# Node phases of a four-layer graph network cut into chunks of 16 columns and merged, and more PSUM buffers and long scans in its last layer

## The chip, the cores and the metric

One Trainium2 chip, one of its cores. The metric is the device time of one execution, in microseconds (us); less is better.

## The reference

Four graph layers are applied one after the other to the same 12500 nodes of 32 features, over 200000 edges (`dst` is sorted, `src` is not). Each layer works on `h = relu(layernorm(x))` and is added to `x`:

```python
x = x + L0(h, src, dst)        # attention, one head; sums over dst
x = x + L1(h, edge_index)      # attention, 4 heads; sums over src, mean of heads, bias
x = x + L2(h, src, dst, ...)   # tensor product with a small network; sums over dst
x = x + L3(h, edge_index)      # two products with batch norm over edges; sums over src
# L3:
ef = concatenate([x[row], x[col]], axis=-1)
h = relu(batch_norm(ef @ W1 + b1, gamma1, beta1))
h = relu(batch_norm(h @ W2 + b2, gamma2, beta2))
out = segment_sum(h, row, num_segments=n)
```

Everything is float32.

## The kernel before, in words

Nodes lie on the chip as 128 partitions of 98 columns (`NC_`), 32 features each: `K.X` holds x, `K.H` holds h. Edges are 128 partitions of 1568 columns (`EC`) in sorted order. A sum over the edges of a node is a running sum along the edge columns (a scan with a factor `keep` that is 0 where a new node begins); the rows of running sums go to DRAM (`rowsS`), and a node's sum is the row of its last edge. The other way, a node's row is given to its edges by scattering it to the place of its first edge (`fill`) and scanning.

The program is a chain of phases. At the end of each (lines 75 to 80, and the end of its block) every engine meets the others at a barrier, and POOL executes a DRAIN before it. Within a phase each engine has its own written order, and semaphores hold them together. Around the change:

- **mend_and_read** (lines 825 to 878): adds the sum carried over from earlier partitions to one row per partition (a small chain over PE and DVE, one gather of 128 rows, one scatter back, lines 871 and 873). Then POOL issues 98 indirect DMAs (line 876), each of which gathers one column of 128 rows into the tile R, and waits for all of them.
- **node1** (line 2351), **node2** (line 2415), **node3** (line 2491), **finish** (line 2550): arithmetic of all 98 columns at once. It divides by the weights' sum or masks, adds to X, makes the layernorm (lines 602 to 629) and multiplies by a small matrix in blocks of 4 columns: PE transposes and multiplies, ACT copies, DVE takes the result (lines 2312 to 2348; in node2 lines 2446 to 2480).
- **put_starts** (lines 881 to 901): POOL issues 98 indirect DMAs (line 896) that scatter one column each, and one gather (line 899); SP stores the same tile as a table. In the second layer its work stands in **prepare_network** (line 1330, scatters in line 1418), beside small transfers of weights and the normalising of the edge vectors `nv` on DVE (lines 1392 to 1398).

The layers call these in order: mend_and_read, node1, put_starts; mend_and_read, node2, prepare_network; mend_and_read, node3, put_starts; and at the end mend_and_read, finish. I call them node stages one to four. No phase begins before all of the one ahead is done.

- **second_product**, phase y (line 2055): 14 chunks of 112 edge columns, 7 groups of 16 in each. Per group PE makes 4 transposes (line 2105), ACT applies scale, shift and relu (2124), PE multiplies (2112), DVE adds the bias and writes yT (2149), ACT squares with an accumulated sum (2129). Per chunk DVE makes the sum of yT (2151) and of the squares (2153), and POOL issues the store of the chunk when both are done (2166). PSUM tiles `pt` and `py` and the tile `rT` have two buffers each, and in each chunk PE and ACT begin and end their pipeline anew.
- **last_sums**, phase r (line 2220): 14 chunks again. ACT applies relu to a whole chunk (2244), PE transposes back (2258), DVE copies out of PSUM (2275), and then scans each of the 32 features in an instruction of its own of 112 columns (2278). POOL issues the store (2293). `pt` has two buffers, so PE stands still while DVE scans.

Of the kernel before, what the change touches and what calls it, by code (L numbers as in the profile page):

```python
# [26 lines left out]
P = 128  # L27
# [798 lines left out]

def mend_and_read(nc, K, name, O, rows, W, ends, op, out):
# [500 lines left out]


def prepare_network(nc, K, wall, sel, unit, gain, O, tile, fill, table, init):  # L1330

    c0 = math.sqrt(2.0) / math.sqrt(10.0) / 4.0
    r32 = math.sqrt(1.5)
    with phase(nc, "prep") as ph:  # L1340

        a = ph.sb("a", [32, 3, KH, MOUT])
        b = ph.sb("b", [48, 2, KH, MOUT])
        ao = ph.sb("ao", [32, 3, MOUT, KH])
        bo = ph.sb("bo", [48, MOUT, KH])
        cc = ph.sb("cc", [32, 1])
        s_z, s_in, s_own, s_done, s_out, s_sel = (ph.sem(x) for x in ("z", "in", "own", "done", "out", "sel"))
        W2 = K.in_W2.rearrange("k (i u w) -> i u k w", i=7, u=MUL)
        sq = ph.sb("sq", [P, EC, 3])
        ln, zero = ph.sb("ln", [P, EC]), ph.sb("zero", [P, 1])  # L1350
        u_in, u_own, u_a, u_b = (ph.sem(x) for x in ("u_in", "u_own", "u_a", "u_b"))
        s_put, s_tab, s_init = ph.sem("put"), ph.sem("tab"), ph.sem("init")
        with nc.Block() as block:

            @block.sync
            def _(sp):
                sp.dma_start(table.rearrange("(p c) w -> p (c w)", p=P), tile.rearrange("p c w -> p (c w)")).then_inc(s_tab, 16)
                sp.dma_start(unit.rearrange("p c w -> p (c w)"), K.vec.rearrange("(p c) -> p c", p=P)).then_inc(u_in, 16)
                sp.dma_start(gain, K.nrm.rearrange("(p c) -> p c", p=P)).then_inc(u_in, 16)
                for r, parts in enumerate(((0, 2, 4), (1, 3, 6))):  # L1360
                    for n, i in enumerate(parts):
                        sp.dma_start(a[16 * r:16 * r + 16, n, :, :], W2[i]).then_inc(s_in, 16)
                for r in range(3):
                    for n, i in enumerate((5, 6)):
                        sp.dma_start(b[16 * r:16 * r + 16, n, :, :], W2[i]).then_inc(s_in, 16)
                sp.wait_ge(s_z, 1)
                sp.wait_ge(s_done, 1)
                rows = lambda t: t.rearrange("p w k -> p (w k)")
                for at, slot, t in ((0, 0, ao[:, 0, :, :]), (0, 1, ao[:, 1, :, :]), (96, 0, ao[:, 2, :, :]),
                                    (32, 0, bo[0:16]), (48, 1, bo[16:32]), (64, 0, bo[32:48])):  # L1370
                    sp.dma_start(wall[at:at + t.shape[0], slot, :], rows(t)).then_inc(s_out, 16)
                for w in range(MOUT):
                    sp.dma_start(wall[80:90, 1, w * KH:(w + 1) * KH], K.in_W1).then_inc(s_out, 16)
                sp.wait_ge(s_out, 16 * 14)

            @block.vector
            def _(v):
                st = Steps(v, s_own)
                v.memset(wall[:], 0.0).then_inc(s_z, 1)
                st.step(v.memset(cc[:], r32 * PW_V * c0))  # L1380
                st.step(v.memset(cc[0:16, :], PW_V * c0))
                v.wait_ge(s_in, 16 * 12)
                st.did(v.tensor_scalar(ao[:, 0:2, :, :], a[:, 0:2, :, :].rearrange("p n k w -> p n w k"), PW_S * c0, None, ALU.mult))
                st.did(v.tensor_scalar(ao[:, 2, :, :], a[:, 2, :, :].rearrange("p k w -> p w k"), cc[:, 0:1], None, ALU.mult))
                st.did(v.tensor_scalar(b[:, 0, :, :], b[:, 0, :, :], INV_SQRT3 * PW_V * c0, None, ALU.mult))
                st.step(v.tensor_scalar(b[:, 1, :, :], b[:, 1, :, :], r32 / 3 * PW_V * c0, None, ALU.mult))
                st.step(v.tensor_tensor(bo[:], b[:, 0, :, :].rearrange("p k w -> p w k"), b[:, 1, :, :].rearrange("p k w -> p w k"), ALU.subtract))
                v.sem_inc(s_done, 1)
                ut = Steps(v, u_own)
                ut.did(v.memset(zero[:], 0.0))  # L1390
                v.wait_ge(u_in, 32)
                ut.step(v.tensor_tensor(sq[:], unit, unit, ALU.mult))
                ut.step(v.tensor_reduce(ln[:], sq[:], AX.X, ALU.add))
                v.sem_inc(u_a, 1)
                ut.did(v.tensor_scalar(gain, gain, TANH_GAIN, None, ALU.mult))
                v.wait_ge(u_b, 1)
                ut.step(v.reciprocal(ln[:], ln[:]))
                ut.step(v.tensor_tensor(unit, unit, ln[:].unsqueeze(2).to_broadcast([P, EC, 3]), ALU.mult))

            @block.scalar  # L1400
            def _(act):
                act.wait_ge(u_a, 1)
                act.activation(ln[:], ln[:], ACT.Sqrt, bias=zero[:, 0:1]).then_inc(u_b, 1)

            @block.gpsimd
            def _(g):
                g.memset(sel[:], 1.0).then_inc(s_sel, 1)
                for r in range(2):
                    g.wait_ge(s_sel, r + 1)
                    sign = 1 - 2 * r  # L1410
                    for n in range(2):
                        ins = g.affine_select(out=sel[:, n, :], in_=sel[:, n, :], compare_op=ALU.is_gt, fill=0.0,
                                              base=(1 if r == 0 else KH) + sign * n * MOUT * KH,
                                              pattern=[[-sign * KH, 32]], channel_multiplier=sign)
                    ins.then_inc(s_sel, 1)
                g.wait_ge(s_sel, 3)
                for c in range(NC_):
                    g.indirect_dma_start(fill, bass.IndirectOffsetOnAxis(ap=O.fill_i[:, c:c + 1], axis=0),
                                         tile[:, c, :], None).then_inc(s_put, 16)
                g.wait_ge(s_tab, 16)  # L1420
                g.indirect_dma_start(init, None, table, bass.IndirectOffsetOnAxis(ap=O.first_i[:], axis=0)).then_inc(s_init, 16)
                g.wait_ge(s_put, 16 * NC_)
                g.wait_ge(s_init, 16)
# [634 lines left out]
def second_product(nc, K, z, coef, out, sums):  # L2058


    G7, NCH = CB // 16, EC // CB
    with phase(nc, "y") as ph:
        zi = [ph.sb(f"zi{k}", [P, CB, D]) for k in range(2)]
        rT = [ph.sb(f"rT{k}", [P, 512]) for k in range(2)]
# [4 lines left out]
        part = ph.sb("part", [P, 2, 2 * G7])  # L2069
        pt = [ph.ps(f"pt{k}", [P, 512]) for k in range(2)]  # L2070
        py = [ph.ps(f"py{k}", [P, 512]) for k in range(2)]
        s_in, s_used, s_y, s_out, s_free = ([ph.sem(f"{x}{k}") for k in range(2)] for x in ("in", "used", "y", "out", "free"))
        s_z, s_w, s_t, s_r, s_p, s_e, s_q, s_own, s_sum = (ph.sem(x) for x in ("z", "w", "t", "r", "p", "e", "q", "own", "sum"))
        pairs = NCH // 2
        with nc.Block() as block:

            @block.sync
            def _(sp):
                sp.wait_ge(s_z, 1)
                for c in range(4):  # L2080
                    sp.dma_start(m2[c * D:(c + 1) * D, c * D:(c + 1) * D], K.in_M2).then_inc(s_w, 16)
                    sp.dma_start(b2[c * D:(c + 1) * D, :], K.in_b2.unsqueeze(1)).then_inc(s_w, 16)
                with sp.Fori(0, pairs) as i:
                    for k in range(2):
                        t = i * 2 + k
                        sp.wait_ge(s_used[k], i + 1)
# [4 lines left out]
            def _(pe):  # L2091
                pe.wait_ge(s_w, 128)
                for k in range(2):
                    pe.sem_inc(s_used[k], 1)
                with pe.Fori(0, pairs) as i:
                    for k in range(2):
                        zf = zi[k][:].rearrange("p c w -> p (c w)")
                        pe.wait_ge(s_in[k], 16 * i + 16)
                        for g in range(G7 + 1):
                            if g < G7:  # L2100
                                n = i * (2 * G7) + k * G7 + g
# [118 lines left out]
def last_sums(nc, K, O, yT, coef, out):  # L2220

    G7, NCH = CB // 16, EC // CB
    with phase(nc, "r") as ph:
# [6 lines left out]
        with nc.Block() as block:  # L2230
# [16 lines left out]
            def _(pe):  # L2247
                for k in range(2):
                    pe.sem_inc(s_used[k], 1)
# [466 lines left out]
```

## Time and profile before

| | us |
|---|---|
| runs: median of 3 (lowest, highest) | 11822.39 (11820.95, 11822.52) |
| profiled execution, its own time | 11807.24 |
| its span, first to last instruction | 11805.6 |
| POOL busy in the span | 7862.9 (67%) |
| DVE busy | 6594.2 (56%) |
| PE busy | 4278.4 (36%) |
| ACT busy | 2705.1 (23%) |

The span is a chain of phases, so shares over the whole say little: a phase is read by its own window, and what counts in it is the engine that is never idle there. Indirect DMAs stand as instructions of POOL, since POOL makes their descriptors; the data moves after that.

### The profile page before, as it was taken

The page shows a single profiled execution, that of the slowest core. Times are in us where ns is not written, and L with a number is a line of the kernel's source. Part 1 is how long each engine was busy: PE and PEld are TensorE (multiplying, and loading weights), DVE is VectorE, ACT ScalarE, POOL GpSimd, SP SyncE. Part 2 cuts the span into 40 slices and gives each one's busy share as a digit, 9 for nine tenths or more (in the row PEclk, how much of TensorE's full clock was granted, in tenths as well). Part 3 has the DMA queues.
Part 4 walks back from the last instruction along what each step waited for, and adds up shares of the span by engine and source line. Part 5 has one row for each costly group of instructions (what it writes and reads, how often), then busy time and mean ns, then how long its engine had stood idle before and what let it go on. Part 6 is the DMA issues. An engine that isn't in the chain of part 4 may idle for free. (4 is left out here: it accounts for less than half of the span.)

```text
span 11805.6 us, 100299 instructions
## 1 busy us (share of the span) xinstructions
PE 4278.4 (36%) x23132; PEld 2355.3 (20%) x23132; DVE 6594.2 (56%) x15724; ACT 2705.1 (23%) x5376; POOL 7862.9 (67%) x7705
## 2 busy tenths in 40 slices
PE   3556770001333333100029999999300000001741
PEld 2445550001222222100023333333100000000221
DVE  7998880243555555289428999999411111111764
ACT  0002220140111111037306666666200000000230
POOL 4777777575777777759747777777467777775003
PEclk9999999999999999999999999999655555555975
DMA  6524442151222222336412222222001111111752
GB/s 251 159 29 105 112 106 27 48 147 44 66 64 64 67 65 66 125 117 238 139 28 37 41 38 41 41 38 41 16 25 26 27 26 26 26 27 68 274 200 95
DMA packets 803515, 938.47 MB, mean 79 GB/s; under 512 B 578623, under 2 KB 692599, under 8 KB 777497
## 3 DMA queue, kind: packets, MB, share of 16 engines
q1 hardware_dynamic: 530438, 499.32, 14.4%
q0 software_dynamic: 236544, 178.09, 7.2%
q10 hardware_dynamic: 36336, 259.29, 5.8%
q14 instruction: 177, 1.44, 0.1%
q8 instruction: 20, 0.33, 0.0%
HBM read 509.11 MB, written 438.97 MB: 80 GB/s over the span
## 5 line engine op out<-in xcount | busy, mean ns | idle before, releaser
L505 POOL DMA_INDIRECT net_g_st<-tab,net_g_ix x1568 | 1651.7, 1053 | 521.5 <-issue 498.5
L505 POOL DMA_INDIRECT sort_g_st<-table_rows,sort_g_ix x1568 | 1479.9, 944 | 635.9 <-issue 510.1
L1178 POOL DMA_INDIRECT perm<-pm_buf,pm_ix x1568 | 1520.8, 970 | 526.3 <-issue 496.5
L1235 POOL DMA_INDIRECT perm<-pm_buf,pm_ix x1568 | 1502.5, 958 | 516.9 <-issue 495.7
L1569 DVE TENSOR_TENSOR net_pr<-net_pp,net_hk 128x1024 f32<-128x1024 f32 x1176 | 1411.4, 1213 | 188.0 <-PE net_pp L1675 117.0
L1220 DVE TENSOR_TENSOR_SCAN pm_buf<-keep_d,pm_buf,pm_in 128x28 f32<-128x28 f32 x1792 | 327.0, 260 | 1621.8 <-DMA pm_ix<-pos_i 1621.4
L452 PE MATMUL pm_rk_look<-pm_rk_run_sb,pm_rk_oh_hi_t 98*128 98x128 f32 x1568 | 571.2, 488 | 1183.9 <-DVE pm_rk_before L409 1168.7
L1675 PE MATMUL net_pp<-net_fT,wall 32*128 32x512 f32 x4704 | 900.4, 646 | 29.2 <-DVE net_pr L1569 27.1
L1979 PE MATMUL z_p<-z_zz,z_one 128*1 128x448 f32 x2 | 1.7, 928 | 2293.0 <-DVEq L1936 2293.0
L1684 PE MATMUL net_py<-net_pr,sel 128*32 128x512 f32 x4704 | 765.6, 613 | 0.7 <-ACT net_o L1825 0.7
L452 PEld LDWEIGHTS pm_rk_look<-pm_rk_run_sb,pm_rk_oh_hi_t 98*128 98x128 f32 x1568 | 411.2, 323 | 1264.6 <-DVE pm_rk_before L409 1262.9
L1037 POOL TENSOR_TENSOR ws_acc<-ws_in,l_vals 128x896 f32<-128x896 f32 x224 | 564.0, 2551 | 127.1 <-DMA ws_in<-perm 127.1
L472 ACT COPY pm_rk_run_sb<-run 98x128 f32<-98x128 f32 x784 | 208.6, 266 | 1893.8 <-PE run L449 1556.8
L1971 ACT ACTIVATE z_sq<-z_b 128x3584 f32<-128x3584 f32 x14 | 44.7, 3193 | 2479.9 <-DVEq L1951 2479.9
L452 PE MATMUL sort_rk_look<-sort_rk_run_sb,sort_rk_oh_hi_t 98*128 98x128 f32 x1568 | 566.1, 486 | 92.1 <-DVE sort_rk_before L409 75.5
L1060 DVE TENSOR_TENSOR_SCAN ws_acc<-ws_keep,ws_acc 128x957 f32<-128x957 f32 x280 | 583.9, 2135 | 3.8
L472 ACT COPY sort_rk_run_sb<-run 98x128 f32<-98x128 f32 x784 | 208.7, 266 | 1461.1 <-issue 1010.9
L1078 ACT COPY ws_row<-ws_acc 128x924 f32<-128x924 f32 (+1 forms) x112 | 492.9, 4401 | 219.7 <-DVEq L1062 214.4
L1143 DVE CAST pm_ix<-pos 128x28 int32 (+1 forms) x56 | 11.0, 196 | 841.9 <-DMA pm_in<-fill_d 841.6
L1979 PEld LDWEIGHTS z_p<-z_zz,z_one 128*1 128x1 f32 x2 | 0.1, 82 | 2293.4 <-DVEq L1936 2293.4
L1675 PE MATMUL net_px<-net_fT,wall 32*128 32x512 f32 x784 | 450.0, 654 | 1.9 <-ACT net_fT L1800 1.9
L452 PEld LDWEIGHTS sort_rk_look<-sort_rk_run_sb,sort_rk_oh_hi_t 98*128 98x128 f32 x1568 | 413.5, 324 | 155.3 <-DVE sort_rk_before L409 150.9
(450 smaller groups left out, 11920.2 us busy)
## 6 DMA issues: line engine op xcount, KB each, us to landing
rowsS<-ws_row SPq DMA_DIRECT2D x56, 1848.0 KB
fill_d<-sort_zero ACTq DMA_DIRECT2D x17, 3136.0 KB
sort_rk_krow<-key_rows ACTq DMA_DIRECT2D x56, 896.0 KB
pm_rk_krow<-key_rows ACTq DMA_DIRECT2D x56, 896.0 KB
perm<-pm_buf,pm_ix POOLq DMA_INDIRECT x3136
unpack_in<-perm SPq DMA_DIRECT2D x8, 3626.0 KB
ws_in<-perm SPq DMA_DIRECT2D x56, 518.0 KB
fill_s<-sort_zero ACTq DMA_DIRECT2D x9, 3136.0 KB
```

What stands on the lines that cost most here:

```text
L452: mm = pe.matmul(S.look[j % 2][:], S.oh_hi_t[k][:, j * P:(j + 1) * P], S.run_sb[j % 2][:], start=True, stop=True)
L472: act.copy(S.run_sb[j % 2][:], K.run[:]).then_inc(S.s_copied, 1)
L505: g.indirect_dma_start(S.st[k][:, j, :], None, S.table, bass.IndirectOffsetOnAxis(ap=S.ix[k][:, j:j + 1], axis=0)).then_inc(S.s_rows[k], 16)
L1037: g.tensor_tensor(acc[j][:, h * D:(h + 1) * D, 1:], inp[k][:, :, 0:D].rearrange("p c d -> p d c"), ex[:, h, bass.ds(t * CH, CH)].unsqueeze ...
L1060: st.did(v.tensor_tensor_scan(x, keep[k][:].rearrange("p f c -> p (f c)"), x, 0.0, ALU.mult, ALU.add))
L1078: act.copy(row[k][:], acc[j][:, :, 1:].rearrange("p f c -> p c f")).then_inc(s_row[k], 1)
L1178: g.indirect_dma_start(out, bass.IndirectOffsetOnAxis(ap=ix[k][:, j:j + 1], axis=0), buf[k][:, j, :], None).then_inc(s_put[k], 16)
L1220: st.did(v.tensor_tensor_scan(buf[k][:, :, c], O.keep[:, bass.ds(col, SG)], inp[k][:, :, c], buf[1 - k][:, SG - 1, c:c + 1], ALU.mult, ALU ...
L1235: g.indirect_dma_start(out, bass.IndirectOffsetOnAxis(ap=ix[k][:, j:j + 1], axis=0), buf[k][:, j, :], None).then_inc(s_put[k], 16)
L1569: v.tensor_tensor(pr[x][j][:], pp[j][:], hk[x][:].unsqueeze(1).to_broadcast([P, 2, BE]), ALU.mult).then_inc(s_pr, 1)
L1675: return pe.matmul(to, wall[32 * g:32 * g + 32, slot, :], fT[x][32 * g:32 * g + 32, :], start=True, stop=True)
L1684: mm = pe.matmul(py[32 * g:32 * g + 32, :], sel[:, n // 4, :], pr[x][j // 2][:, j % 2, :], start=n < 4, stop=n >= 2)
```

## The change: what it does

A chunk is 16 columns of nodes (`NCHUNKS`: six of 16 and one of 2). Each node stage becomes one phase. NodeRows holds what mend_and_read did, Starts what put_starts did, NodeNorm the layernorm of a chunk. POOL issues the mend, all 98 gathers, and then, chunk by chunk, the 98 scatters; DVE, ACT and PE work on a chunk as soon as its own semaphore counts its gathers. `finish` stores X chunk by chunk. All of prepare_network's other work goes into node2's phase (its DVE work behind the last chunk). The put_starts of the tile tA, later in the third layer, stays as it is. Of the three node functions node3 is shown; node1 and node2 have the same form.

```diff
+class NodeRows:
+    def gpsimd(self, g):
+        S, O = self, self.O
...
+        g.wait_ge(S.s_back, 16)
+        for q, (a, b) in enumerate(NCHUNKS):
+            for c in range(a, b):
+                g.indirect_dma_start(S.out[:, c, :], None, S.rows,
+                                     bass.IndirectOffsetOnAxis(ap=O.last_i[:, c:c + 1], axis=0)).then_inc(S.s_out[q], 16)
+    def arrived(self, eng, q):
+        a, b = NCHUNKS[q]
+        eng.wait_ge(self.s_out[q], 16 * (b - a))
+class Starts:
+    def sync(self, sp):
+        sp.wait_ge(S.s_done, len(NCHUNKS))
+        sp.dma_start(S.table.rearrange("(p c) w -> p (c w)", p=P), S.tile.rearrange("p c w -> p (c w)")).then_inc(S.s_tab, 16)
+    def gpsimd(self, g):
+        for q, (a, b) in enumerate(NCHUNKS):
+            g.wait_ge(S.s_done, q + 1)
+            for c in range(a, b):
+                g.indirect_dma_start(S.fill, bass.IndirectOffsetOnAxis(ap=S.O.fill_i[:, c:c + 1], axis=0),
+                                     S.tile[:, c, :], None).then_inc(S.s_put, 16)
+        g.wait_ge(S.s_tab, 16)
+        g.indirect_dma_start(S.init, None, S.table, bass.IndirectOffsetOnAxis(ap=S.O.first_i[:], axis=0)).then_inc(S.s_init, 16)
...
+def node3(nc, K, rows, R, fill, table, init):
...
+            @block.gpsimd
+            def _(g):
+                NR.gpsimd(g)
+                T.gpsimd(g)
...
+                NR.vector(v)
+                v.wait_ge(s_w, 144)
+                for q in range(len(NCHUNKS)):
+                    NR.arrived(v, q)
+                    add_sums(v, st, K, K.o_d, R, q)
+                    LN.vector(v, st, q)
+                    v.sem_inc(bp.s_h, 1)
+                    bp.vector(v, q)
+                    v.wait_ge(s_h, bp.blocks(q)[-1] + 1)
+                    v.sem_inc(T.s_done, 1)
```

In second_product `rT`, `pt` and `py` get four buffers. PE makes the transposes two groups ahead and ACT the relu three groups ahead, across the borders of chunks; POOL's store waits for DVE's bias additions alone; the accumulated squares go straight into `sums`, so DVE's small sum of them falls away.

```diff
-                                mm.then_inc(s_t, 1)
...
+                transposes(0, 0)
+                transposes(0, 1)
+                with pe.Fori(0, pairs - 1) as i:
+                    for n in range(G14):
+                        transposes(*later(i, n + 2))
+                        product(i, n)
...
+                    for n in range(G14):
+                        relu(*later(i, n + 3))
+                        square(i, n)
...
-                        st.step(v.tensor_reduce(sums[:, 0, bass.ds((i * 2 + k) * G7, 1)], yT[k][:], AX.X, ALU.add))
-                        v.wait_ge(s_q, i * (2 * G7) + (k + 1) * G7 + 2)
-                        st.step(v.tensor_reduce(sums[:, 1, bass.ds((i * 2 + k) * G7, 1)], part[:, 1, k * G7:(k + 1) * G7], AX.X, ALU.add))
+                        v.sem_inc(s_y[k], 1)
+                        st.step(v.tensor_reduce(sums[:, 0, bass.ds((i * 2 + k) * G7, 1)], yT[k][:], AX.X, ALU.add))
                         v.sem_inc(s_y[k], 1)
...
-                        g_.wait_ge(s_y[k], 2 * i + 2)
+                        g_.wait_ge(s_y[k], 2 * i + 1)
```

last_sums works on 28 halves of 56 columns, with four buffers of the load and of `acc`. `acc` is now features by columns with one place ahead for the value carried in, so one scan runs over 16 features: 912 elements with `keep` spread in PSUM by ACT (`turn` and `wide_keep` below are ACT's; DVE's `turn` is the same with `parts[:2]`). DVE and ACT turn two of the four `pt` tiles each (16 columns; the last has 8); POOL turns the scanned tile back into rows, and SP loads and stores.

```diff
+                def turn(i, j):
...
+                    for g, c, w in parts[2:]:
+                        act.wait_ge(s_t, n * 4 + g + 1)
+                        act.copy(acc[j][:, :, 1 + c:1 + c + w], pt[g][:, 0:w * D].rearrange("p (c f) -> p f c", f=D)).then_inc(s_ca, 1)
+                def wide_keep(i, j):
...
+                    for h in range(2):
+                        act.wait_ge(s_acc, 2 * n + h + 1)
+                        act.copy(keep[h][:, :, 1:], O.keep[:, bass.ds(n * HB, HB)].unsqueeze(1).to_broadcast([P, D // 2, HB])).then_inc(s_keep, 1)
...
-                        for c in range(D):
-                            st.did(v.tensor_tensor_scan(acc[k][:, :, c], O.keep[:, bass.ds((i * 2 + k) * CB, CB)], acc[k][:, :, c],
-                                                        acc[1 - k][:, CB - 1, c:c + 1], ALU.mult, ALU.add))
+                    for h in range(2):
+                        v.wait_ge(s_keep, 2 * n + h + 1)
+                        st.step(v.tensor_tensor(acc[j][:, f, 0], acc[j - 1][:, f, HB], keep[h][:, :, 0], ALU.add))
+                        v.tensor_tensor_scan(x, keep[h][:].rearrange("p f c -> p (f c)"), x, 0.0, ALU.mult, ALU.add).then_inc(s_acc, 1)
...
+                        g_.wait_ge(s_acc, 2 * (i * NBUF + j) + 4)
+                        g_.wait_ge(s_out[j % 2], 16 * (i * 2 + j // 2) + 16)
+                        g_.tensor_copy(row[j % 2][:], acc[j][:, :, 1:].rearrange("p f c -> p c f")).then_inc(s_row, 1)
```

## Rows read from the trace of the kernel before

**Rows 1.** Windows: us, busy PE, PEld, DVE, ACT, POOL, clock, DMA share, GB/s.
```profile
2525.90:2857.80 331.90, 17.46 (x78) 15.04 (x78) 40.88 (x80) 8.26 (x27) 191.57 (x199) 1.00 0.09 16
...
5755.90:6146.60 390.70, 63.30 (x303) 61.96 (x303) 78.41 (x67) 17.70 (x28) 199.41 (x204) 1.00 0.13 35
...
8392.00:8715.10 323.10, 20.20 (x78) 13.07 (x78) 39.78 (x66) 8.26 (x27) 189.27 (x199) 0.53 0.07 15
...
11652.00:11805.60 153.60, 1.00 (x3) 0.60 (x3) 7.70 (x6) 0.00 (x0) 94.53 (x100) 0.50 0.10 21
...
11121.30:11371.20 249.90, 156.78 (x588) 84.01 (x588) 129.23 (x127) 134.74 (x294) 7.52 (x14) 0.89 0.52 206
...
11381.70:11652.00 270.30, 83.64 (x392) 63.87 (x392) 222.19 (x548) 47.27 (x14) 7.43 (x14) 0.60 0.49 190
```

**Rows 2.** Groups by line, POOL alone, first node stage (from 2526 to 2858).
```profile
L876 POOL DMA_INDIRECT l_R<-rowsS,od_last_i x98 | 93.6, 955 | 31.0 <-issue 29.6 <-DMA rowsS<-ms_row,od_mend_i 1.5
L896 POOL DMA_INDIRECT fill_d<-t,od_fill_i x98 | 95.0, 969 | 95.5 <-PEq L886 65.9 <-issue 29.6
```

**Rows 3.** Groups by line, POOL alone, second node stage (from 5756 to 6147).
```profile
L1418 POOL DMA_INDIRECT fill_d<-H,od_fill_i x98 | 103.0, 1051 | 29.9 <-issue 29.6 <-POOL sel L1412 0.3
L1407 POOL MEMSET sel<- 128x64 f32 x1 | 0.2, 153 | 115.3 <-POOLq L79 115.3
```

**Rows 4.** Groups by line, POOL alone, third node stage (from 8392 to 8715).
```profile
L896 POOL DMA_INDIRECT fill_d<-tB,od_fill_i x98 | 93.9, 958 | 89.5 <-PEq L886 59.9 <-issue 29.6
```

**Rows 5.** One line each: POOL drain ending the last mend_and_read, a put_starts, the permute.
```profile
L839 POOLq DRAIN  x1: 8224/8224/8224, 11782.0 to 11782.0; - x1
...
L886 POOLq DRAIN  x1: 8150/8150/8150, 2849.0 to 2849.0; - x1
...
L1195 POOLq DRAIN  x1: 24221/24221/24221, 10709.1 to 10709.1; - x1
```

**Rows 6.** Windows: node2 alone, before its phase is merged.
```profile
5896.20:6000.40 104.20, 60.56 (x294) 60.20 (x294) 48.81 (x45) 16.10 (x27) 0.00 (x0) 1.00 0.00 1
```

**Rows 7.** Groups by line, node2: its products with a broadcast factor.
```profile
L2440 DVE TENSOR_TENSOR l_R<-l_R,n_rec 128x3136 f32<-128x3136 f32 x4 | 13.4, 3420 | 0.0
```

**Rows 8.** Timeline, inside prepare_network: start, us, engine, line.
```profile
6021.18 5.06 DVE L1392 TENSOR_TENSOR prep_sq<-nv 128x4704 f32<-128x4704 f32 x1
...
6021.26 5.81 POOL L1418 DMA_INDIRECT fill_d<-H,od_fill_i  x1 [0.30 <-issue]
```

**Rows 9.** Groups by line, phase y (second_product).
```profile
L2124 ACT ACTIVATE y_rT<-y_pt,coef 128x512 f32<-128x512 f32 x98 | 73.6, 764 | 20.8 <-PE y_pt L2105 17.3 <-ACT y_junk L2129 2.5
...
L2149 DVE TENSOR_SCALAR y_yT<-y_py,y_b 128x512 f32<-128x512 f32 x98 | 72.4, 749 | 107.4 <-PE y_py L2112 104.5 <-DVE sums L2153 2.9
...
L2129 ACT ACTIVATE y_junk<-y_yT 128x512 f32<-128x512 f32 x98 | 61.6, 628 | 85.5 <-DVE y_yT L2149 85.4
...
L2151 DVE TENSOR_REDUCE sums<-y_yT 128x3584 f32 x14 | 54.4, 3886 | 2.1 <-DVE y_yT L2149 2.1
```

**Rows 10.** One line: the stores of y (first and last start at the end).
```profile
L2166 POOL DMA_DIRECT2D yrows<-y_yT x14: 531/531/588, 11154.0 to 11363.2; - x14
```

**Rows 11.** Windows: first_sums in its steady part.
```profile
10900.00:11080.00 180.00, 151.05 (x374) 31.28 (x372) 172.60 (x390) 35.13 (x11) 0.00 (x0) 0.94 0.91 343
```

**Rows 12.** Groups by line, phase r (last_sums).
```profile
L2278 DVE TENSOR_TENSOR_SCAN r_acc<-keep_s,r_acc 128x112 f32<-128x112 f32 x448 | 155.8, 433 | 2.2 <-DVE r_acc L2275 2.2
...
L2275 DVE COPY r_acc<-r_pt 128x512 f32<-128x512 f32 x98 | 66.1, 690 | 37.1 <-PE r_pt L2258 31.5 <-DVE r_acc L2278 5.3
```

**Rows 13.** Groups by line, phase ws0 (weighted_sums): long scans and their copies.
```profile
L1037 POOL TENSOR_TENSOR ws_acc<-ws_in,a 128x896 f32<-128x896 f32 x56 | 141.8, 2531 | 102.1 <-DMA ws_in<-rows 102.1
L1060 DVE TENSOR_TENSOR_SCAN ws_acc<-ws_keep,ws_acc 128x957 f32<-128x957 f32 x56 | 120.5, 2152 | 1.9
L1078 ACT COPY ws_row<-ws_acc 128x924 f32<-128x924 f32 x56 | 104.6, 1867 | 61.0 <-DVEq L1062 55.7 <-DMA rowsS<-ws_row 5.2
...
L1071 ACT COPY ws_keep<-keep_d 128x924 f32 x52 | 48.6, 935 | 0.0
```

More of the change, by code:

```diff
@@ L1327 @@
 PW_S, PW_V = 0.17677669529663687, 0.25
[L1330 to L1423, printed above, removed]
@@ new lines, in _ @@
+                for k in range(2):
+                    sp.sem_inc(s_out[k], 16)
+                for j in range(NBUF):
+                    load(0, j)
+                with sp.Fori(0, quads - 1) as i:
+                    for j in range(NBUF):
+                        sp.wait_ge(s_t, (i * NBUF + j) * 4 + 4)
+                        load(i + 1, j)
+                        store(i, j)
+                for j in range(NBUF):
+                    store(quads - 1, j)
+                for k in range(2):
+                    sp.wait_ge(s_out[k], 16 * (NH // 2) + 16)
@@ L2263, in _ @@
+                with act.Fori(0, quads - 1) as i:
+                    for j in range(NBUF):
+                        relu(*later(i, j + 2))
+                        turn(*later(i, j + 1))
+                        wide_keep(*later(i, j + 1))
+                for j in range(NBUF - 1):
+                    if j + 2 < NBUF:
+                        relu(quads - 1, j + 2)
+                    turn(quads - 1, j + 1)
+                    wide_keep(quads - 1, j + 1)
             @block.vector
@@ new lines, in _ @@
+                turn(0, 0)
+                with v.Fori(0, quads - 1) as i:
+                    st.loop(i, 2 * NBUF)
+                    for j in range(NBUF):
+                        turn(*later(i, j + 1))
+                        run(i, j)
+                st.end_loop(quads - 1)
+                for j in range(NBUF):
+                    if j + 1 < NBUF:
+                        turn(quads - 1, j + 1)
+                    run(quads - 1, j)
+                st.step(v.tensor_copy(K.ends[:, 0:D], acc[NBUF - 1][:, :, HB]))
@@ L2457, in _ @@
[L2457 to L2471 removed]
+                NR.tensor(pe)
@@ new lines, in _, with finish @@
+            @block.scalar
+            def _(act):
+                for q in range(len(NCHUNKS)):
+                    LN.scalar(act, q)
+                    bp.scalar(act, q)
+            @block.tensor
+            def _(pe):
+                NR.tensor(pe)
+                pe.wait_ge(s_w, 144)
+                for q in range(len(NCHUNKS)):
+                    bp.tensor(pe, q)
+def finish(nc, K, rows, R):
+    with phase(nc, "fin") as ph:
+        NR = NodeRows(nc, K, ph, K.o_s, rows, D, K.ends[:, 0:D], R)
+        s_own, s_x, s_out = ph.sem("own"), ph.sem("x"), ph.sem("out")
+        with nc.Block() as block:
+            @block.tensor
+            def _(pe):
+                NR.tensor(pe)
+            @block.gpsimd
+            def _(g):
+                NR.gpsimd(g)
+            @block.vector
+            def _(v):
+                st = Steps(v, s_own)
+                NR.vector(v)
+                for q in range(len(NCHUNKS)):
+                    NR.arrived(v, q)
+                    add_sums(v, st, K, K.o_s, R, q)
+                    v.sem_inc(s_x, 1)
@@ L2688, in program @@
             R = lsb("l3_R", [P, NC_, D])
-            mend_and_read(nc, K, "ms3", K.o_s, rowsS3, D, K.ends[:, 0:D], ALU.add, R[:])
-            finish(nc, K, R[:])
+            finish(nc, K, rowsS3, R[:])
     return K
```

734 lines of the change are left out of this document (491 added, 243 removed).

## The prediction

> **What bounds the kernel now.** I read the windows of the six stages that the change touches [rows 1], then groups by line, and last single lines. In the first three node stages POOL is busy for 192, 199 and 189 us of 332, 391 and 323, and everything else is short: these stages are two trains of 98 indirect DMAs with a hole between them. The hole is what to see: POOL's first scatter waits 65.9 us [rows 2], 115.3 us (there before the small work on `sel`) [rows 3] and 59.9 us [rows 4]. In it stand the wait for the last gather, a drain, two barriers and all arithmetic. Within a train one DMA takes 955 to 969 ns and 0.30 us pass before the next (29.6 us over 97) [rows 2], so 1.26 us each; nothing in the change alters that. Stage four has one train and then 23 us more. In phase y no engine is near its window: DVE 129 and ACT 135 of 250 us; DVE waits 104.5 us for products and ACT 85.4 us for DVE [rows 9]: a chain with too few buffers. In phase r DVE is busy 222 of 270 us [rows 1], 155.8 of them in 448 short scans [rows 12].
>
> **The node stages.** The scatters follow the gathers at once, if chunks are ready. Removed are the three holes, each less the regular pause of 0.3: 65.6, 115.0 and 59.6, together 240.2 us (the `sel` work of stage two moves ahead of the mend and costs the same there).
>
> Are chunks ready? 16 gathers take 20.2 us. The heaviest arithmetic is node2's: 104.2 us for 98 columns with PE busy 60.6 and DVE 48.8, nearly one after the other [rows 6], so 17 us for 16 columns, and I add 5 for starting its small pipelines again: 22. Chunk 0 lands some 30 us into the stage: 20.2 of gathers, about 6 of mend (stage four's 153.6 less 98 x 1.26, 8.2 of drain, 1.5 of waiting for landings and the 15.4 behind the drain give 5), 2 of landing. The sixth is done after 30 + 6 x 22 = 162, and its scatters are due at 132 + 5 x 20.2 = 233. DVE falls a little behind the gathers and it costs nothing; it would from 34 us a chunk. The work on weights and `nv`, 28 us of DVE (78.4 in the stage's window less node2's 48.8 and small ones) [rows 1, 6], then runs beside scatters, as before. The table's store waits for all chunks, for SP's weight transfers in stage two too, and is needed only by POOL's last gather, 60 us later: nothing.
>
> What comes in the hole's place: first the **drain**. It takes 8.22 us after 100 indirect DMAs, 8.15 after 99 and 24.2 after 1568 [rows 5]. The first two differ by what one DMA is worth in proportion (82 ns); the last says that it is bounded. A merged phase has 199, so I take 16.4, 8.2 more than the one drain that stays in the sum; ends: nothing more, or 16 more. Three stages: -24.6.
>
> Second, **DVE now works beside the gathers.** A product of two SBUF tiles that ran for 5.06 us kept a DMA of POOL for 5.81 instead of 0.96 [rows 8], and the 98 scatters beside that work average 1051 ns against 958 elsewhere [rows 3, 4], 9 us in all, which stay. A product costs 3.42 us for all 98 columns [rows 7]. Of this kind (two SBUF inputs, or a fast copy or maximum at half the price) stage one has 5 and 2, stage two 8 and 1 and small ones, stage three 5 and 1, stage four 2: 20.7, 31.6, 18.9 and 6.8, 78 us. Ends: 0, if short ones of 0.7 us slip between the moments at which POOL needs the port, and 78. I take half, since nothing shown lies nearer to either: 10, 16, 9 and 3.
>
> The Trainium skill (SBUF — State Buffer, section Who interferes with whom) says that a DVE instruction with two SBUF inputs contends with a GpSimd instruction that reads SBUF, and that the second to issue waits for the whole of the first. By that rule [rows 8] is the general case, and 78 us would be nearer than 38.
>
> **Stage four.** The drain begins at 11782.0 and lasts 8.22 [rows 5]; the span ends 15.4 us later. The last chunk is two columns, masked, added and stored beside that drain, so the drain ends the program: 15.4 go, and the wait for landings ahead of the drain (1.5, as the like one in [rows 2]), less 0.5 for the barrier and 3 for the port: 13.
>
> Node stages: 240.2 - 24.6 - 35 + 13 = 193.6.
>
> **Phase y.** Stores are issued every (11363.2 - 11154.0) / 13 = 16.09 us [rows 10]. With four buffers and work ahead over the borders, four things bound a chunk: DVE 7 x 0.749 + 3.886 = 9.1 us; ACT 7 x (0.764 + 0.628) = 9.7 [rows 9]; DMA: 206 GB/s over 249.9 us is 3.68 MB a chunk [rows 1], and first_sums moved 343 GB/s in steady state [rows 11]: 10.7; PE 156.8 / 14 = 11.2 by its modelled ends, at a clock of 0.89 [rows 1]. While DVE sums, 3.9 us, PE goes on into four PSUM tiles, but ACT's squares wait, and its lead of three groups (4.2 us) just covers it. They are so close that I take a little above the highest: 11.3 us, ends 10.7 and 14 (most of the coupling left). Saved 13 x 4.8 = 62, and 4 because the first store no longer waits for a sum: 66. PE is busier than before, so I expect no lower clock.
>
> **Phase r.** Short scans cost 155.8 us. A long one takes 2152 ns for 957 elements [rows 13], 2.25 ns each, so 912 take 2.05 us. DVE per half chunk: two turns at 0.65 (0.69 in [rows 12], overlapping), two small additions at 0.2 (ends 0 and 0.69, that of a copy of 512), two scans 4.1, signals 0.2: 6.0 us. ACT: relu of 1792 and two keeps of 896 elements at 1.01 ns, turns of 768 at 2.02 (the rate of its turning copy) [rows 13]: 5.2. POOL: 1792 elements; its nearest row, 896 in 2531 ns, gives 5.1, the rate of ACT's plain copy 1.8. I take 5.1. DMA: 1.84 MB at 343 GB/s: 5.4. So DVE bounds it, narrowly: 28 x 6.0 = 168, 10 us before the first scan (load, relu, transposes), 11 after the last (POOL's turn, store, barrier): 189 against 270.3, saved 81. The ends are 175 and 245, the latter for cycles of 8.
>
> **The sum:** 193.6 + 66 + 81 = 341. Against the profiled execution's own time (11807.24; span 11805.6) it is 11466; the median of the runs shown lies 15.2 above it, so 11822.4 - 341 = **11481**.
>
> **Rivals.**
> - *The port takes its full price* (0.12): 78 instead of 38 us. For it: [rows 8]; against: chunks' instructions are shorter than POOL's 1.26. Time 11521.
> - *Phase r is bound by the turns or by ACT* (0.14). ACT pays 2.02 ns an element for a turning copy against 1.01 for a plain one; if DVE pays likewise for strided PSUM reads, its two turns cost 2.1, and any delay passes between engines with 0.8 us of slack. Cycles of 8: 28 x 2 = 56 less. Time 11537.
> - *Phase y stays tied together* (0.08): 14 us a chunk, 35 less. Time 11516.
> - *The chunks don't overlap* (0.03): a chunk of node2 takes 40 instead of 22 us, so the sixth is ready at 270 and not at 233. 37 less: 11518.
> - *Better* (0.08): the drain stays at 8.2 and the port costs nothing: 11481 - 25 - 38 = 11418.
> - *Slower* (0.03): POOL's turn in phase r. No row shows POOL turning such a tile. It decides from the point where phase r takes 270 + 260 = 530 us: (530 - 21) / 28 = 18.2 us a half, 10 ns an element where [rows 13] has 2.8. At 12 ns, 21.5 us: 623 us, time 11822 + 353 - 260 = 11915.
>
> **How the numbers follow.** The forecast has 0.52. The range reaches from the better case to a little past the bound phase r: 11420 to 11555. Within 0.2% (24 us, about what a measurement of this kernel can tell from no change) is left only where several mishaps meet: 0.01; slower 0.03; faster 0.96.
>
> **What would show it.** Right: in stages one to three POOL's 98 gathers and 98 scatters in one train with no wait over 1 us between them, ending in a drain near 16.4 us; stage one near 284 us, two near 300, three near 280; means of the gathers 0.1 to 0.2 us above 955; the last phase ending on POOL's drain; stores of y every 11.3 us; a DVE period of 6.0 us in phase r with POOL's turn near 5. Wrong: scatters that wait for chunks, a drain of another length, DVE waiting in phase r for ACT, POOL or loads.

## The result and the profile after

The changed kernel takes **11446.94 us**, median of 4 runs (11435.93 to 11450.32), beside 11822.45 (11820.95 to 11831.36) for the kernel before on the same chip: ratio 0.9679, 95% interval 0.9662 to 0.9696. 375.5 us are saved where 341 were forecast; the time lies in the forecast's range. The profiled execution took 11435.93, its span is 11434.3.

Windows of the six stages after, in the order of [rows 1] (columns as there):

```profile
2526.70:2797.20 270.50, 20.82 (x78) 15.94 (x78) 56.48 (x176) 9.76 (x33) 195.31 (x199) 1.00 0.11 20
5699.50:5986.20 286.70, 66.38 (x303) 62.76 (x303) 94.94 (x181) 19.46 (x34) 204.21 (x204) 1.00 0.18 47
8235.50:8506.10 270.60, 29.88 (x78) 17.72 (x78) 49.29 (x126) 9.76 (x33) 194.04 (x199) 0.53 0.08 18
11294.40:11434.30 139.90, 1.00 (x3) 0.60 (x3) 9.66 (x18) 0.00 (x0) 96.91 (x100) 0.50 0.12 23
10914.70:11100.40 185.70, 138.28 (x588) 79.46 (x588) 125.36 (x113) 127.71 (x294) 7.53 (x14) 0.92 0.71 277
11110.90:11294.50 183.60, 82.87 (x392) 72.52 (x392) 156.46 (x172) 123.44 (x140) 96.75 (x28) 0.58 0.76 280
```

Against [rows 1] the node stages give back 61.4, 104.0, 52.5 and 13.7, together 231.6 us (forecast 193.6); phase y 64.2 (66); phase r 86.7 (81). That is 382.5; the two spans differ by 371.3. The missing 11 are in phases that no one touched: the ranked permute took 2046.0 us before and 2049.5 after, the edge network 2244.8 and 2248.7, the last permute 2018.3 and 2021.1. In the two permutes it is POOL's own time for one indirect DMA: the 1568 of the ranked one average 972.0 ns after and 969.9 before, those of the last one 960.2 and 958.2. Of the ten later kernels with merged stages, six have the times of before in the ranked permute (969 to 970 ns, 2045 to 2046 us) and four longer ones (971 ns, 2048 to 2049 us); the edge network took 2240 to 2253 in them. So the change does not force it. None of the three traces with the old stages shows it, though, so whether the change has a hand in it stays open.

POOL's groups in stage one after, to be read against [rows 2]:

```profile
L2451 POOL DMA_INDIRECT l_R<-rowsS,od_last_i x98 | 96.3, 982 | 31.0 <-issue 29.6 <-DMA rowsS<-n_nr_row,od_mend_i 1.5
L2477 POOL DMA_INDIRECT fill_d<-t,od_fill_i x98 | 96.0, 980 | 29.9 <-issue 29.9
```

The 65.9 us are gone: 98 scatters with 29.9 us before them, all of it the regular 0.3 us, and no wait for a chunk. Stage two also shows something new:

```profile
L2477 POOL DMA_INDIRECT fill_d<-H,od_fill_i x98 | 103.6, 1057 | 29.8 <-issue 29.8
L2451 POOL DMA_INDIRECT l_R<-rowsS,os_last_i x98 | 96.7, 987 | 33.5 <-issue 29.6 <-DMA rowsS<-n_nr_row,os_mend_i 4.0
...
L2447 POOL DMA_INDIRECT rowsS<-n_nr_row,os_mend_i x1 | 1.0, 1001 | 7.4 <-DVE n_nr_row L2441 7.4
```

POOL now waits 7.4 and 4.0 us inside the mend, where it waited 3.1 and 1.6 before: 6.7 more. The same places before:

```profile
5760.95 0.98 POOL L873 DMA_INDIRECT rowsS<-ms_row,os_mend_i  x1 [3.12 <-DVE ms_row L867]
5763.50 0.97 POOL L876 DMA_INDIRECT l_R<-rowsS,os_last_i  x1 [1.57 <-DMA rowsS<-ms_row,os_mend_i]
```

Phase y and phase r by line after, to be read against [rows 9] and [rows 12]:

```profile
L2112 PE MATMUL y_py<-y_rT,y_m 128*128 128x512 f32 x196 | 106.0, 623 | 26.7 <-DVE y_yT L2170 26.4 <-ACT y_rT L2134 0.3
L2134 ACT ACTIVATE y_rT<-y_pt,coef 128x512 f32<-128x512 f32 x98 | 75.7, 772 | 17.6 <-PE y_pt L2105 17.4
L2170 DVE TENSOR_SCALAR y_yT<-y_py,y_b 128x512 f32<-128x512 f32 x98 | 70.8, 748 | 51.9 <-PE y_py L2112 44.8 <-DVE sums L2173 7.1
L2141 ACT ACTIVATE y_junk<-y_yT 128x512 f32<-128x512 f32 x98 | 61.2, 625 | 35.9 <-DVE y_yT L2170 35.9
...
L2173 DVE TENSOR_REDUCE sums<-y_yT 128x3584 f32 x14 | 54.4, 3886 | 3.5 <-DVE y_yT L2170 3.5
```

```profile
L2373 DVE TENSOR_TENSOR_SCAN r_acc<-r_keep,r_acc 128x912 f32<-128x912 f32 x56 | 115.2, 2057 | 1.9
L2397 POOL COPY r_row<-r_acc 128x1792 f32<-128x1792 f32 x28 | 96.8, 3455 | 100.4 <-DVE r_acc L2373 100.4
...
L2326 ACT COPY r_keep<-keep_s 128x896 f32 x48 | 43.7, 911 | 36.5 <-DVE r_acc L2373 36.5
L2361 DVE COPY r_acc<-r_pt 128x512 f32<-128x512 f32 x56 | 36.2, 686 | 16.9 <-PE r_pt L2300 12.3 <-DVE r_acc L2373 4.5
L2318 ACT COPY r_acc<-r_pt 128x512 f32<-128x512 f32 x28 | 16.4, 587 | 0.9 <-PE r_pt L2300 0.9
...
L2372 DVE TENSOR_TENSOR r_acc<-r_acc,r_keep 128x16 f32<-128x16 f32 x56 | 9.3, 166 | 0.0
```

In phase y, DVE sums a chunk once (14 x 3.9 us), and three engines have holes round it: DVE waits 44.8 us for PE, PE 26.4 for DVE, ACT 35.9 for DVE. In phase r, 448 scans became 56 of 2.06 us, ACT and POOL wait for DVE, and DVE waits for next to nothing but the first products: DVE is the bound, as forecast.

The drain at the end of stage one; POOL's last indirect DMA before it (the row of `init`) began at 2785.39 and took 1.00 us:

```profile
L2603 POOLq DRAIN  x1: 8316/8316/8316, 2788.1 to 2788.1; - x1
```

### The profile page after: what moved, and what is told of

It reads as the page before. It is cut to its first block and busy times, and to the rows that moved or that the text cites. A ratio compares the mean times of both kernels' runs of the same rounds, so it can differ in the third digit from the quotient of the medians.

```text
span 11434.3 us, 100867 instructions
## 1 busy us (share of the span) xinstructions
PE 4277.6 (37%) x23132; PEld 2366.7 (21%) x23132; DVE 6569.3 (57%) x15616; ACT 2779.2 (24%) x5520; POOL 7985.7 (70%) x7719
```

## The experiments

**Which part saves what.** Three kernels take one part of the change each: the node stages alone; `second_product` and `norm2` alone; `last_sums` alone. Whole functions of the two kernels are exchanged. For phase y alone, the difference from the kernel before begins

```diff
-        rT = [ph.sb(f"rT{k}", [P, 512]) for k in range(2)]
+        rT = [ph.sb(f"rT{k}", [P, 512]) for k in range(4)]
...
-        pt = [ph.ps(f"pt{k}", [P, 512]) for k in range(2)]
-        py = [ph.ps(f"py{k}", [P, 512]) for k in range(2)]
...
+        pt = [ph.ps(f"pt{k}", [P, 512]) for k in range(4)]
+        py = [ph.ps(f"py{k}", [P, 512]) for k in range(4)]
...
```

> The four node stages as changed, phases y and r as before. Theory (the parts add up, as their windows do): the stages' windows in the trace of after are 61.4, 104.0, 52.5 and 13.7 us shorter than in that of before, so this one is 232 us below before, 11591. Rival (the unchanged phases, 11 us longer in the trace of after, pay for the merged ones, by tiles that lie elsewhere): 221 us below, 11601, and the ranked permute and the edge network 3 to 4 us longer here and in no other part.

> Only phase y (and the sum of squares read after it) as changed. Theory: 64 us below before, 11758, stores of y every 11.7 us. Rival (it only works because something else changed, or the unchanged phases pay here): less than 55 us.

> Only phase r as changed. Theory: 87 us below before, 11736, a half chunk every 5.9 us. Rival: the clock or the DMA queues that it meets after the old phase y are others, and it saves less than 75 us.

Measured beside 11820.08 for the kernel before: 11592.42, ratio 0.9807 [0.9791, 0.9823], 227.7 less; 11754.02, 0.9945 [0.9928, 0.9961], 66.1 less; 11728.32, 0.9923 [0.9907, 0.9940], 91.8 less. Together 385.5 beside 375.5 for the whole, which ran on another chip: the parts add up within their intervals, and none gives back what another gained. The 227.7 of the node stages lie between the theory's 232 and the rival's 221, and the rival's other sign was there: with the merged stages the ranked permute took 3.0 us more than in the two other parts, the edge network 6.7 or more and the last permute 2.4.

**Does the cut into chunks pay, or the merging alone?** Everything stays as changed, with one chunk of 98 columns.

```diff
-NCH_ = 16
+NCH_ = 100
+C4 = NCH_ // 4
...
-        return range(4 * q, min(4 * q + 4, NB))
+        return range(C4 * q, min(C4 * q + C4, NB))
...
```

> The changed kernel with all 98 columns in one chunk: the phases are merged, but no arithmetic lies beside POOL's work. Theory (the overlap with the gathers and scatters is worth it, merging alone little): the holes come back nearly whole, 50 + 105 + 48 us, and 7 us at the end: 210 us above the changed kernel, 11657. Rival (most of the gain of the node stages is the removed drain of 8.2 us, the barriers and the landings): each hole is 20 us shorter than that, and the time is near 11590.

11634.26, ratio 0.9844 [0.9827, 0.9860]: 185.8 us saved where the changed kernel saves 375.5, so 190 us worse, nearer the theory's 210 than the rival's 143. POOL's scatters in stage one of it:

```profile
L2478 POOL DMA_INDIRECT fill_d<-t,od_fill_i x98 | 95.2, 971 | 78.1 <-DVEq L2644 48.5 <-issue 29.6
```

The hole is back with 48.5 us: all arithmetic of the stage, without the drain and the barriers of [rows 2]. From here on the time of a phase is that from its first instruction to its last, up to 1 us less than the windows above: 269.5, 285.9, 269.8 and 139.1 us for the changed kernel's four stages, 185.2 for phase y and 183.1 for phase r. In this measure the four stages took 1158.1 us without chunks and 964.3 with them; before, 1197.0. So some four fifths of the gain of the merged stages are the chunks' own.

**Must the gathers overlap with the arithmetic too?** Here each engine waits for all gathers before its first chunk; the chunks then overlap with scatters alone.

```diff
-        a, b = NCHUNKS[q]
-        eng.wait_ge(self.s_out[q], 16 * (b - a))
+        for x, (a, b) in enumerate(NCHUNKS):
+            eng.wait_ge(self.s_out[x], 16 * (b - a))
```

> The changed kernel, but every chunk's arithmetic waits until all 98 gathers have landed. It still lies beside the scatters, chunk by chunk. Theory (what has to be hidden is the arithmetic of one chunk, the rest hides behind the scatters): POOL waits before its first scatter for one chunk, 13 us in stages one and three and 23 in two, and in stage two 4 more since a chunk takes 21 us and its scatters 20.3; stage four 5 us later. Together 58 us above the changed kernel, 11505. Rival (the overlap with the gathers is what counts): the holes come back, 187 us above, as with one chunk.

This kernel and three further ones (seven squares, no sum in phase y, two turns of POOL) were executed once each, on one chip, where the kernel before took 11796.82. So small differences are read from their phases. 11462.81 is 54 us above the changed kernel on that chip; its 11408.5 there is an estimate, worked out from the three other kernels, each less what it adds or saves in the phases that it alters. POOL's scatters in stages one and two:

```profile
L2477 POOL DMA_INDIRECT fill_d<-t,od_fill_i x98 | 97.2, 992 | 42.7 <-issue 29.6 <-DVEq L2643 13.2
```

```profile
L2477 POOL DMA_INDIRECT fill_d<-H,od_fill_i x98 | 102.3, 1044 | 54.9 <-issue 28.1 <-DVEq L2761 26.9
```

What is left uncovered is the landing of the last gather and one chunk: 13.2 us where a chunk takes 11.8, and 22.7 where it takes 21.5. The other 4.2 us of stage two are five waits of 0.83, since 16 scatters take a little less than a chunk. All further chunks hide beside scatters. The four stages took 1013.4 us, so most of the gain would be had with this half alone.

**The port.** The square of the layernorm, a product of two SBUF tiles, is made seven times instead of once.

```diff
-        st.step(v.tensor_tensor(sq, H, H, ALU.mult))
+        for _ in range(7):
+            st.step(v.tensor_tensor(sq, H, H, ALU.mult))
```

> The changed kernel with the square of the layernorm made seven times instead of once: six more products of two SBUF inputs of 0.62 us per chunk, 4 us more of DVE's time, in stages one to three. Theory (most short products end before POOL needs the port: in the trace of after, 23 us of them cost the gathers 3 to 4 us): 24 us more of them cost 3 to 4 us in each stage, 10 us in all. Rival (a product holds POOL for its whole length): 72 us in all. If neither, the mean of the gathers tells the price.

11419.49, 11 us above. The three stages took 272.4, 287.9 and 272.7 us, and in two other kernels on that chip, with these stages as changed, 269.0, 284.3 and 269.1 at most: 10.6 together. The products and POOL's gathers in stage one:

```profile
L2509 DVE TENSOR_TENSOR n_nn_sq<-H 128x512 f32<-128x512 f32 x42 | 29.1, 692 | 1.4
```

```profile
L2451 POOL DMA_INDIRECT l_R<-rowsS,od_last_i x98 | 98.9, 1009 | 31.0 <-issue 29.6 <-DMA rowsS<-n_nr_row,od_mend_i 1.5
```

26 more us of products in a stage (42 and 7 short ones instead of 6 and 1) cost 3.4 to 3.9 us of it, some 14%. The mean gather rose from 982 to 1009 ns. The rival that each product is paid in full is refuted.

Single rows of the changed kernel, in stage one, show where the price comes from:

```profile
2555.86 0.69 DVE L2635 TENSOR_TENSOR l_R<-l_R,n_rec 128x512 f32<-128x512 f32 x1
2556.09 1.29 POOL L2451 DMA_INDIRECT l_R<-rowsS,od_last_i  x1 [0.30 <-issue]
2556.58 0.69 DVE L2636 TENSOR_TENSOR X<-X,l_R 128x512 f32<-128x512 f32 x1
...
2558.95 0.96 POOL L2451 DMA_INDIRECT l_R<-rowsS,od_last_i  x1 [0.30 <-issue]
2558.96 0.71 DVE L2508 TENSOR_TENSOR n_nn_sq<-H 128x512 f32<-128x512 f32 x1
```

The gather at 2556.09 begins while a product has 0.46 us to run, and takes 0.33 longer than its neighbours' 0.96. The product at 2556.58 begins inside a gather and costs nothing, nor does the one at 2558.96. The lines of [rows 8] show the same: 4.98 us to run, 4.85 longer. So it is for every gather and scatter of the changed kernel's four stages: one that begins during a product loses what is left of it less 0.12 to 0.14 us in nearly every case, a few that begin within 0.02 us of the product's own beginning lose nothing, and a product that begins inside one costs it 0.03 us at most. Some 50 of 686 were hit and lost 22.7 us, 8.0 of them to the two long products, which cost 8.6 in the kernel before. What a product costs is thus a matter of whether POOL begins an indirect DMA while it runs.

**What sets phase y's period?** The sum over a chunk of `yT` is left out (the mean of the second batch norm is taken as zero), so its time is that of a kernel with less work.

```diff
+                st.step(v.memset(sums[:, 0, :], 0.0))
...
-                        st.step(v.tensor_reduce(sums[:, 0, bass.ds((i * 2 + k) * G7, 1)], yT[k][:], AX.X, ALU.add))
```

> The changed kernel without DVE's sum over yT in phase y (left out: the mean of the second batch norm, taken as zero). Theory (a chunk of 11.7 us is the tie between DVE's 3.9 us sum and the groups that wait for it, over a DMA floor of 10.7): stores of y every 10.7 us, 13 us less. Rival 1 (no DMA floor): every 9.7 us, by ACT, 26 us less. Rival 2 (DMA alone bounds it): no change.

11373.55, 35 less; phase y took 151.4 us and stores went every 9.12. Windows of that phase (columns as in [rows 1]), the second an inner stretch:

```profile
10900.00:11030.00 130.00, 129.13 (x581) 75.24 (x579) 72.06 (x98) 125.09 (x291) 6.98 (x13) 0.99 0.89 358
```

```profile
10956.00:11001.00 45.00, 44.73 (x206) 26.16 (x206) 24.91 (x35) 43.75 (x104) 2.65 (x5) 1.00 0.98 397
```

The gain is larger than the theory and both rivals gave. DMA moved 397 GB/s, so the 343 GB/s of [rows 11] is no limit here, and the same products took 9.12 us a chunk, so 11.2 was no floor of PE either. ACT (125.1 of 130 us) and PE by its modelled ends are full. What the sum costs is the tie: for 3.9 us PE and ACT live on the tiles in flight. The clock adds little: in the trace after it fell to half twice in the phase, for 3.4 us each, and here it stayed at full speed to the last product.

**The same sum in seven pieces,** each after the next group's addition, so that no engine waits long. Here nothing is left out.

```diff
+                        def piece(g):
+                            v.wait_ge(s_e, i * G14 + k * G7 + g + 4)
+                            st.did(v.tensor_reduce(sums[:, 0, bass.ds(i * G14 + (k * G7 + g), 1)],
+                                                   yT[k][:, g * 512:(g + 1) * 512], AX.X, ALU.add))
...
+                            if g:
+                                piece(g - 1)
...
```

> The changed kernel; DVE's sum over yT is cut into seven pieces, each made one group behind the bias addition, so nothing waits 3.9 us for it. Theory (the tie to the long sum costs 2.6 us a chunk, since without the sum stores come every 9.12 us at 403 GB/s, ACT's pace): DVE needs 7 x (0.67 + 0.61) + 0.3 = 9.3 us, stores every 9.5 us, 2.2 us x 13 and a bit less at the end: 30 us below the changed kernel. Rival (DVE's additional waits for its own additions make it the bound): every 10.5 us, 15 us less. Against the kernel before: 405 us less by the theory, 390 by the rival.

11389.18 beside 11805.54, ratio 0.9646 [0.9631, 0.9661]. Phase y took 154.2 us, a store every 9.38, for an expected 9.5. Its window, and the sum:

```profile
10920.00:11055.00 135.00, 130.29 (x582) 75.53 (x580) 124.20 (x196) 127.03 (x294) 7.52 (x14) 0.99 0.88 346
```

```profile
L2170 DVE TENSOR_REDUCE sums<-y_yT 128x512 f32 x98 | 65.0, 674 | 0.0
```

DVE works longer on the sum (65.0 us against 54.4), and the phase is 31 us shorter: the length of the one instruction was the cost, not its work.

**Is POOL's turn what paces phase r?** It is made twice, and the second waits for the first.

```diff
+                        g_.tensor_copy(again[:], acc[j][:, :, 1:].rearrange("p f c -> p c f")).then_inc(s_again, 1)
+                        g_.wait_ge(s_again, i * NBUF + j + 1)
...
```

> The changed kernel, in phase r POOL turns each tile twice (into a spare tile first). Theory (DVE bounds the half chunk at 5.9 us and POOL's 3.5 us are free): POOL becomes the bound at 2 x 3.46 + 0.2 = 7.1 us a half, 34 us more, and DVE's own instructions stay as long as they are. Rival (POOL's copy takes the port from DVE): DVE's additions or copies lengthen too, and it is more than 50 us.

11441.66, 33 more; a half every 6.94 us. The two turns are 6.87 of them:

```profile
L2398 POOL COPY r_again<-r_acc 128x1792 f32<-128x1792 f32 x28 | 96.9, 3459 | 35.2 <-DVE r_acc L2374 35.2
L2401 POOL COPY r_row<-r_acc 128x1792 f32<-128x1792 f32 x28 | 95.4, 3406 | 3.6
...
L2362 DVE COPY r_acc<-r_pt 128x512 f32<-128x512 f32 x56 | 36.2, 687 | 42.5 <-POOL r_row L2401 32.9 <-PE r_pt L2301 9.3 <-DVE r_acc L2374 0.2
```

Twice the turn is POOL's own bound and no more, so one turn (3.46 us of 5.88) had 2.4 us to spare; nor did it slow DVE, whose copies took 687 ns here and 686 with one turn.

**Relieve DVE in phase r.** ACT turns three of the four PSUM tiles of a half, DVE one.

```diff
-                    for g, c, w in parts[2:]:
+                    for g, c, w in parts[1:]:
...
-                    for g, c, w in parts[:2]:
+                    for g, c, w in parts[:1]:
...
```

The first pair of lines is ACT's, the second DVE's.

> The changed kernel; in phase r ACT turns three of the four PSUM tiles and DVE one. Theory (DVE bounds the half chunk of 5.88 us, ACT has 1.2 us to spare): DVE falls to 5.25, ACT rises to 5.3, a half every 5.45 us, 12 us below the changed kernel. Rival (ACT's keeps, which wait for the scans, then come late, and DVE waits for them): no gain, 5.9 us or more.

11396.82, ratio 0.9654 [0.9639, 0.9668]; phase r 166.2 us, a half every 5.28: 17 us less, for an expected 12. DVE's turns are now 28:

```profile
L2361 DVE COPY r_acc<-r_pt 128x512 f32<-128x512 f32 x28 | 19.4, 692 | 16.9 <-PE r_pt L2300 13.1 <-DVE r_acc L2373 3.7
```

**Stage two's mend.** SP sends the edge vectors and the twelve pieces of weights only after the mended rows have landed.

```diff
+                sp.wait_ge(NR.s_back, 16)
...
```

> The changed kernel; in stage two SP issues the edge vectors and the weights only when the mended rows are back in DRAM. Theory (the mend's two small transfers stand behind SP's in the DMA engines: POOL waits 7.4 and 4.0 us there against 3.1 and 1.6 in the kernel before): 6.6 us less. Rival (the wait is DVE's and PE's chain of the mend): no change.

11415.90, ratio 0.9668 [0.9653, 0.9683]. Stage two took 276.5 us where it took 285.9, 9.4 less, and the waits in the mend are short again:

```profile
L2451 POOL DMA_INDIRECT l_R<-rowsS,os_last_i x98 | 94.9, 968 | 31.1 <-issue 29.5 <-DMA rowsS<-n_nr_row,os_mend_i 1.6
L2447 POOL DMA_INDIRECT rowsS<-n_nr_row,os_mend_i x1 | 1.0, 999 | 2.5 <-DVE n_nr_row L2441 2.5
```

7.3 of the 9.4 us are these two waits, for an expected 6.6: SP's transfers were in the way. 1.9 are in the gathers, 968 ns instead of 987, and they need not be SP's doing. The kernel with the shift to ACT, whose SP sends at once, has 962 there and a stage two of 282.6 us: how many gathers begin during a product differs from one kernel and run to the next.

**All three together.**

> All three edits together. They touch different phases, so they add: 30 + 12 + 7 = 49 us below the changed kernel, a ratio to before of 0.964. If the rivals hold for y and r: 0.967.

**11370.09 us** (11359.79 to 11374.54, 5 runs), ratio 0.9632 [0.9619, 0.9645]: 435 us below the kernel before, and with its interval below that of the changed kernel. Stage two, phase y and phase r took 276.7, 154.3 and 166.8 us, together 56 us less than in the trace of the changed kernel, for an expected 49.

## Why the prediction was right, and where it was wrong

**What bounds the kernel** was right: the holes between POOL's trains were the cost of the node stages, and chunks fill them. They were ready early, and no scatter waited; a chunk of node2 takes 21.5 us (in the run in which chunks wait for all gathers) where 22 were taken. Stages one to three took 270.5, 286.7 and 270.6 us where about 284, 300 and 280 were to be seen, and two terms account for most of that.

**The drain, a wrong reading of [rows 5].** The forecast took the length of a drain's row for its cost and let it grow with the number of DMAs: 8.2 us more in each merged phase, 24.6 in all. Compare ends, not lengths. After 199 DMAs the last one ends at 2786.4 and the drain at 2796.4, 10.0 us later, of which 1.7 are the wait for landings. Before, after 99, it was 2847.3 and 2857.2 [rows 5]: 9.9. POOL's timeline of the kernel before shows the last DMA of that stage, and the end of a train of 1568:

```profile
2846.33 0.99 POOL L899 DMA_INDIRECT init<-tab,od_first_i  x1 [0.30 <-issue]
...
10709.20 0.95 POOL L1235 DMA_INDIRECT perm<-pm_buf,pm_ix  x1 [0.30 <-issue]
...
10723.09 0.96 POOL L1235 DMA_INDIRECT perm<-pm_buf,pm_ix  x1 [0.30 <-issue]
10734.98 0.96 POOL L896 DMA_INDIRECT fill_s<-tA,os_fill_i  x1 [10.92 <-PEq L886]
```

The drain of 24.2 us behind that train "began" at 10709.1, when twelve DMAs of the train were still to start, and ended at 10733.3, 9.2 after the last. The changed kernel's last phase shows it once more:

```profile
L2900 POOLq DRAIN  x1: 23634/23634/23634, 11409.9 to 11409.9; - x1
```

```profile
11423.95 1.36 POOL L2451 DMA_INDIRECT l_R<-rowsS,os_last_i  x1 [0.30 <-issue]
```

That train has 98 DMAs, as in [rows 5], yet the row is three times as long: here no wait stands between the train and the drain. It ends 8.2 us after the last gather. So the price is 8 to 9 us behind the last DMA, for 98 as for 1568 (10 where a wait for landings stands between). The Trainium skill (Perfetto Trace Analysis, section Sequencer-only Instruction (DRAIN, etc)) starts such a row when the sequencer executes it, with its semaphores satisfied; the trace agrees, for the row begins 14 us before POOL's last DMA does. The step took 24.6 us too much off the gain.

**The port, a term mis-sized.** Of 78 us of products half was taken, 38. POOL's busy time in the four windows rose by 3.7, 4.8, 4.8 and 2.4, together 15.7 (against [rows 1]), which is a fifth; the run with seven squares gives 14%. 14.1 of the 15.7 are what gathers and scatters lost to products (22.7 against 8.6), as told with that run; the rest is some 3 ns more in each of the others. The Trainium skill (SBUF — State Buffer, section Who interferes with whom) lets the second to issue wait until the first is done. The single rows agree, for short products as for the 5 us ones of [rows 8]: 0.46 us were left and 0.33 lost. What failed is the step from there to a price: from [rows 8] each product was taken to cost up to its whole length, but it costs only what is left of it when POOL begins a DMA, and POOL begins one every 1.26 us.

**Stage four** was right: 13.7 for 13. **Not foreseen** was stage two's mend, 6.7 us by the two waits, with SP's transfers in the way, as the run with SP held back showed. The node stages add up: 240.2 less 15.7, plus 16 for stage four's end without its port term, less 6.7, is 233.8 beside 231.6. That the port is nearly free and the drain unchanged is what the case "Better" held, with a chance of 0.08; what kept the time above its 11418 is the port's 15.7, the mend's 6.7 and the 11 us in untouched phases, while phases y and r gave 4 more than forecast. The two errors on the node stages, 24.6 and 22, went the same way, and the range held them because it reached down to that case.

**Phase y: near in size, wrong in three of its four bounds.** 11.72 us a chunk for 11.3, saved 64 for 66. But DMA's 10.7, PE's 11.2 and ACT's 9.7 bound nothing: 9.12 were reached. For DMA, the rate of one phase was taken for the chip's. For PE, 156.8 us of busy time before became 130.9 without the sum, at a clock of 0.92 instead of 0.89. ACT's rows overlap, so its means add up to more than its busy time, 127.7 / 14 = 9.12 us a chunk. The Trainium skill (HBM Reference, section Specifications (TRN2)) gives a core that streams alone about 425 GB/s, and 397 were seen here. The real bound was the one the text called "just covered": while DVE sums for 3.9 us, PE and ACT come to wait. In the profile's list of waits of phase y after (waiting, waited for, us in total, times, longest):

```profile
ACT y_junk L2141 <- DVE y_yT L2170: 35.9, 14, 3.5
...
PE y_py L2112 <- DVE y_yT L2170: 26.4, 13, 2.3
```

These come once a chunk, as the sum does. The tie costs 2.6 us a chunk (11.72 for 9.12), and as it stood in none of the four bounds, it was luck that the 11.3 came out near.

**Phase r: right.** DVE bounds it, a half took 5.88 us for 6.0, the scan 2.06 for 2.05. POOL's turn took 3.46 us where the row of another shape gave 5.1, and ACT's turn out of PSUM took 587 ns for 512 elements, where [rows 13] suggested 2.02 ns each: 1034. Both terms were too dear, and neither was on the path. Hence the slack that the shift to ACT used. The Trainium skill (GPSIMD Engine Reference, section 7. Performance pitfalls for Q7 kernels) has about 2.9 cycles an element for strides above 8 bytes; an estimate from it at 1.2 GHz is 4.3 us for 1792, and 3.46 was measured, which decides.

## What to carry to other kernels

Where one engine makes descriptors in two trains with arithmetic between, merge the phases and cut the arithmetic: most of the gain comes once the second train can start behind one chunk. Take a drain's cost from where the last operation ends to where the drain ends, never from its row's length. Price a contended port by what is left of one engine's instruction when the other begins, and not by whole instructions. And where engines are chained through a few tiles, look for the longest single instruction: in seven pieces the same sum gave back 31 us though it then took 11 us more of its engine.

## What the runs showed of the hardware that was not expected

- A drain of POOL ends 8 to 9 us after the last indirect DMA, be it after 98 (8.2) or 1568 (9.2).
- An indirect DMA of POOL that begins while DVE makes a product of two SBUF tiles takes longer by what is left of the product less some 0.13 us: 0.33 with 0.46 us left, 4.85 with 4.98 left. A product that begins inside one costs it nothing. Products of 0.69 us so cost some 14% of their own time.
- POOL's turning copy of 128x1792 takes 3.46 us, 1.93 ns an element; ACT reads a turned PSUM tile at 1.15 ns an element, though its turning copy in SBUF costs 2.0 [rows 13].
- Large transfers of SP ahead of two small indirect DMAs delay their landing by 7 us in all.
